# Two graph layers on one core: weight remainders on GpSimd, a second bank of reaches copied by ScalarE, column maxima spread as three 16-bit parts

## The diff under test

- `turn_reach` makes one bank of reaches in place of two. ScalarE's new `reach_far` copies it into the second bank with 128 nodes' worth added; `near_rows` waits for that.
- `spread_max` was one float32 matmul of a matrix of ones with a diagonal matrix that VectorE built. VectorE now splits the four maxima of a partition into three bf16 parts, and 12 bf16 matmuls of 128 columns add the parts up.
- `column_max` is an elementwise maximum of two halves in place of a reduction over a transposed view.
- The five weight remainders are computed by GpSimd, not VectorE.
- In query block 1 the masked copy of step 4 moves ahead of the shift of step 3.
- The order of the calls on SyncE, VectorE, ScalarE and TensorE is another one throughout the first 400 us.

```diff
# GpSimd: constants, and the remainders of the weights (VectorE's w_low(0..4) are gone)
-            nc.gpsimd.memset(step[:], float(P)).then_inc(consts_ready, 1)
-            nc.gpsimd.memset(ones[:], 1.0).then_inc(consts_ready, 1)
+            pool.wait_ge(consts_ready, 1)
+            nc.gpsimd.tensor_copy(one_b[:], ident[:]).then_inc(consts_ready, 1)
...
+            for n in range(5):
+                pool.wait_ge(w_loaded[n], 16)
+                pool.wait_ge(w_hi[n], 16)
+                nc.gpsimd.tensor_tensor(w_split[n][1], w_f[n], w_split[n][0], ALU.subtract).then_inc(w_lo, 1)
...
             pool.wait_ge(b_loaded, 32)
             pool.wait_ge(w_lo, 2)
             with pool.Fori(0, NB) as b:
                 post(b)
# VectorE: the maxima
-                nc.vector.tensor_reduce(col_max, run_max.rearrange("p u i -> p i u"), axis=AX.X,
-                                        op=ALU.max).then_inc(colmax_ready, 1)
+                nc.vector.tensor_tensor(col_max, run_max[:, 0, :], run_max[:, 1, :], ALU.max).then_inc(colmax_ready, 1)
...
-                nc.vector.tensor_tensor(diag_max, ident[:].unsqueeze(1).to_broadcast([P, E, P]),
-                                        max_col.unsqueeze(2).to_broadcast([P, E, P]),
-                                        ALU.mult).then_inc(diag_ready, 1)
+                order.mark(nc.vector.tensor_copy(parts[:, 0, :], max_col))
+                order.wait()
+                order.mark(nc.vector.tensor_tensor(rest[:, 0, :], max_col, parts[:, 0, :], ALU.subtract))
+                order.wait()
+                order.mark(nc.vector.tensor_copy(parts[:, 1, :], rest[:, 0, :]))
+                order.wait()
+                nc.vector.tensor_tensor(parts[:, 2, :], rest[:, 0, :], parts[:, 1, :],
+                                        ALU.subtract).then_inc(diag_ready, 1)
...
-                if i is 1 and g is 2:
-                    add_mask(i, 3, 1, 3)
+                if i is 1 and (g is 2 or g is 3):
+                    add_mask(i, g + 1, (g + 1) // 2, (g + 1) % 4)
                 if probs:
                     shift(i, g)
                 if scores:
-                    if not (i is 1 and isinstance(g, int) and 1 <= g <= 3):
+                    if not (i is 1 and isinstance(g, int) and 1 <= g <= 4):
                         add_mask(i, g, jb, r)
# ScalarE: the second bank
+            def reach_far(b):
+
+                act.wait_ge(reach_turned, b)
+                nc.scalar.activation(far[:, 1, :], far[:, 0, :], ACT.Copy, scale=1.0,
+                                     bias=P * PICK * PICK_BYTE).then_inc(far_ready, 1)
...
-                act.wait_ge(reach_turned, b)
+                act.wait_ge(far_ready, b)
# TensorE: turn_reach and spread_max
-                nc.tensor.matmul(far[:, 1, :], step[:].to_broadcast([P, P]), ident16[:].unsqueeze(1).to_broadcast([P, E, P]),
-                                 start=True, stop=False, skip_group_check=True)
-                for u in range(2):
-                    for q in range((b - 1) % 2 * E, (b - 1) % 2 * E + E):
-                        last = nc.tensor.matmul(far[:, u, q % E * P:(q % E + 1) * P],
-                                                spread[:, q:q + 1].to_broadcast([P, P]), ident16[:],
-                                                start=(u == 0), stop=True, skip_group_check=True)
+                for q in range((b - 1) % 2 * E, (b - 1) % 2 * E + E):
+                    last = nc.tensor.matmul(far[:, 0, q % E * P:(q % E + 1) * P],
+                                            spread[:, q:q + 1].to_broadcast([P, P]), ident16[:],
+                                            start=True, stop=True, skip_group_check=True)
...
-                nc.tensor.matmul(mc, ones[:], diag_max.rearrange("p e q -> p (e q)"), start=True,
-                                 stop=True).then_inc(max_spread, 1)
+                for e in range(E):
+                    for n in range(3):
+                        last = nc.tensor.matmul(mc[:, e * P:(e + 1) * P], parts[:, n, e:e + 1].to_broadcast([P, P]),
+                                                one_b[:], start=(n == 0), stop=(n == 2))
+                last.then_inc(max_spread, 1)
# one stretch of the new orders: ScalarE's first stage
-            ln0_std(0)
             near_first(8)
             near_first(9)
-            ln0_h(0)
             near_first(10)
             near_first(11)
-            ln0_std(2)
+            ln0_std(0)
             near_first(12)
             near_first(13)
-            ln0_h(1)
+            ln0_h(0)
...
# and SyncE's: the columns of adj before the x of the same time
             load_rows(0)
+            load_cols(0, 1)
             load_x(0)
             load_x(1)
-            load_cols(0, 1)
```

More of the change, by code:

```diff
@@ L99, in two_layers @@
         ident16 = sb("ident16", [P, P], F16)
-        step = sb("step", [P, 1], F16)
-        ones = sb("ones", [P, P], F32)
+        one_b = sb("one_b", [P, P], BF16)
         eps_col = sb("eps_col", [P, 1], F32)
@@ L327, in _ @@
             load_cols1(1)
+            load_rows(3)
             load_cols1(2)
-            load_rows(3)
+            load_cols1(3)
             load_w(0, W1)
@@ L669, in _ @@
             scan(0, 1)
+            pick(0, 0)
             ln0_a(0)
-            pick(0, 0)
+            pick(0, 1)
+            scan(0, 2)
             ln0_b(0)
+            pick(0, 2)
             ln0_a(2)
@@ L683, in _ @@
             ln0_b(4)
-            pick(0, 3)
+            pick(0, 4)
             scan(1, 1)
+            scan(1, 2)
+            scan(2, 0)
             split_h(3)
             ln0_a(6)
+            pick(0, 5)
+            scan(2, 1)
             split_h(4)
             ln0_b(6)
[L690 to L694, removed]
+            pick(0, 6)
             scan(2, 2)
@@ L705, in _ @@
             split_h(7)
+            pad_rows(1)
             scan(4, 0)
-            pad_rows(1)
-            w_low(0)
+            scan(4, 1)
             hid_low(0)
+            scan(4, 2)
+            scan(5, 0)
             pick(1, 0)
-            w_low(1)
             pick(1, 1)
             add_selves(1)
-            scan(4, 1)
+            scan(5, 1)
             pick(1, 2)
-            scan(4, 2)
-            scan(5, 0)
-            scan(5, 1)
+            scan(5, 2)
             pick(1, 3)
             pick(1, 4)
-            scan(5, 2)
-            scan(6, 0)
             pick(1, 5)
@@ L737, in _ @@
             scan(8, 0)
+            pad_rows(2)
             scan(8, 1)
-            pad_rows(2)
+            scan(8, 2)
             h_low(0)
-            scan(8, 2)
+            scan(9, 0)
+            scan(9, 1)
             hid_low(1)
             pick(2, 0)
-            scan(9, 0)
+            pick(2, 1)
             q_low(0)
             v_low(0)
-            pick(2, 1)
+            scan(9, 2)
             pick(2, 2)
             add_selves(2)
-            scan(9, 1)
-            scan(9, 2)
             scan(10, 0)
@@ L765, in _ @@
             scan(12, 0)
+            scan(12, 1)
+            h_low(1)
             pad_rows(3)
-            h_low(1)
-            scan(12, 1)
             scan(12, 2)
+            scan(13, 0)
+            scan(13, 1)
+            hid_low(2)
             pick(3, 0)
-            scan(13, 0)
-            hid_low(2)
+            q_low(1)
+            scan(13, 2)
             pick(3, 1)
+            v_low(1)
+            scan(14, 0)
             pick(3, 2)
-            q_low(1)
             pick(3, 3)
             add_selves(3)
[L778 to L785, removed]
             scan(14, 1)
@@ L788, in _ @@
             scan(15, 0)
+            pick(3, 4)
+            scan(15, 1)
+            scan(15, 2)
+            pick(3, 5)
+            pick(3, 6)
+            pick(3, 7)
             add_residual(2)
-            scan(15, 1)
+            pad_rows(4)
             scale_h(2)
-            scan(15, 2)
             scan(16, 0)
             scan(16, 1)
-            pad_rows(4)
-            h_low(2)
             scan(16, 2)
             scan(17, 0)
+            pick(4, 0)
+            h_low(2)
+            pick(4, 1)
+            scan(17, 1)
             hid_low(3)
-            pick(4, 0)
-            scan(17, 1)
+            pick(4, 2)
+            pick(4, 3)
             q_low(2)
-            v_low(2)
-            pick(4, 1)
-            pick(4, 2)
             scan(17, 2)
[L807 to L810, removed]
             pick(4, 4)
             add_selves(4)
+            v_low(2)
             pick(4, 5)
@@ L815, in _ @@
             pick(4, 7)
-            add_residual(3)
+            scan(18, 0)
+            scan(18, 1)
+            scan(18, 2)
             scan(19, 0)
-            scale_h(3)
             scan(19, 1)
@@ L821, in _ @@
             scan(20, 0)
+            add_residual(3)
+            scan(20, 1)
+            scale_h(3)
             pad_rows(5)
-            h_low(3)
-            scan(20, 1)
             scan(20, 2)
             scan(21, 0)
+            scan(21, 1)
```

(154 more changed lines are left out.)

154 lines of the change are left out of this document (67 added, 87 removed).

## What the kernel has to compute

```python
h = relu(layernorm(x))
_, idx = top_k(adj.astype(float32), 16)
hidden = h + h[idx].sum(axis=1) / 16
x = x + relu(hidden @ W1 + b1) @ W2 + b2        # W1 256x512, W2 512x256

h = relu(layernorm(x))
q, k, v = h @ Wq.T, h @ Wk.T, h @ Wv.T          # 256 wide
scores = where(adj.T, q @ k.T, -1e30)
x = x + where(adj.T, softmax(scores, axis=1), 0) @ v
```

## Where the time went without the edit

| | us |
|---|---|
| time, median of 3 runs | 1104.84 (1101.03 to 1104.91) |
| time of the profiled execution | 1101.69 |
| its span | 1099.7 |
| TensorE busy in the span | 1071.3 (97%) |
| VectorE busy | 883.6 (80%) |
| ScalarE busy | 682.1 (62%) |
| GpSimd busy | 369.4 (34%) |
| TensorE busy in 0 to 60 / 60 to 120 / 120 to 180 / 500 to 600 us | 47.79 / 56.85 / 60.00 / 99.48 |
| TensorE's granted clock in 460 to 500 / 500 to 600 us | 0.96 / 1.00 |
| VectorE L593, a remainder of a weight, 128x1024 / 128x512 | 1.22 / 0.68 each |
| GpSimd L491, a subtraction of 128x1024; L475, of 128x512 | 2.32; 1.39 each |
| VectorE L938, two 128x512 float32 operands; a 128x4 operation | 0.69; 0.16 each |
| TensorE waiting on ScalarE's L1059 in 0 to 130 us | 5.7 |

### One profiled run, no edit

The page is one execution under the profiler, slowest core; times in us unless marked ns, Lnnn a source line. Parts: engine busy times, 40 slices in busy tenths (PEclk is TensorE's granted clock), DMA queues, the critical chain, the costliest instruction groups (busy, mean ns, idle before and its releaser), DMA issues.

```text
span 1099.7 us, 19913 instructions
## 1 busy us (share of the span) xinstructions
PE 1071.3 (97%) x6997; PEld 672.4 (61%) x6997; DVE 883.6 (80%) x990; ACT 682.1 (62%) x733; POOL 369.4 (34%) x193
## 2 busy tenths in 40 slices
PE   6989999999999999999999999999999999999998
PEld 2355655565555655556666666666666666666687
DVE  7989887985874358987898898888888888889891
ACT  7986976878677345465546556455465466465474
POOL 2031111301022010254345345344345344445475
PEclk9999999999999999999999999999999999999999
DMA  9732451523511212101002002002002002002010
GB/s 341 194 125 96 154 172 60 171 97 116 190 40 58 77 41 95 39 29 29 20 20 86 27 21 86 19 29 82 23 24 80 19 29 86 19 29 67 0 39 20
DMA packets 68314, 81.06 MB, mean 74 GB/s; under 512 B 4144, under 2 KB 52144, under 8 KB 68272
## 3 DMA queue, kind: packets, MB, share of 16 engines
q1 hardware_dynamic: 26864, 50.74, 13.8%
q10 hardware_dynamic: 39792, 28.84, 8.1%
q0 software_dynamic: 1616, 0.92, 0.6%
HBM read 68.81 MB, written 12.58 MB: 74 GB/s over the span
## 4 chain that ended last, share of the span: by engine, by line
issue 66%; POOL 23%; PE 6%; ACT 2%; DVE 1%; POOLq 1%; DMA 0%; SPq 0%; DVEq 0%; ACTq 0%
POOL region L491 18%; POOL region L475 3%; POOL region L472 2%; PE ps L1535 2%; PE ps L1806 1%; PE ps L1808 1%; PE ps L1807 1%; ACT v_lo L1045 1%; ACT region L1059 1%; ACT region L1050 0%; DMA region<-in_adj 0%; POOLq L490 0%; DVE region L599 0%; DVE region L516 0%; PE ps L1474 0%
## 5 line engine op out<-in xcount | busy, mean ns | idle before, releaser
L491 POOL TENSOR_TENSOR region<-region 128x1024 f16<-128x1024 f32 x128 | 297.1, 2323 | 394.2 <-ACT region L1431 394.1
L1430 ACT ACTIVATE region<-region 128x1024 f16 (+1 forms) x128 | 135.4, 1057 | 285.0 <-DVE region L945 278.9
L1806 PE MATMUL ps<-v_hi,region 128*128 (+1 forms) x1024 | 280.1, 274 | 0.8 <-POOL region L491 0.8
L1808 PE MATMUL ps<-v_hi,region 128*128 (+1 forms) x1024 | 279.4, 273 | 0.0
L1807 PE MATMUL ps<-v_lo,region 128*128 (+1 forms) x1024 | 278.8, 272 | 0.0
L1787 PE MATMUL ps<-region,kT_hi 128*128 (+1 forms) x1024 | 263.7, 380 | 5.4 <-DVE region L910 5.4
L1535 PE MATMUL ps<-region 128*128 128x512 fp8e4 (+4 forms) x1216 | 227.9, 345 | 1.0 <-DVE region L549 1.0
L910 DVE SCALAR_TENSOR_TENSOR region<-region,ps 128x512 f32 (+2 forms) x256 | 168.8, 681 | 56.0 <-PE ps L1787 53.9
L923 DVE TENSOR_TENSOR region<-region 128x1024 f32<-128x1024 f32 x112 | 178.3, 1592 | 19.6 <-DVE region L910 15.2
L1535 PEld LDWEIGHTS ps<-region 128*128 128x128 f16 x1216 | 110.3, 98 | 108.0 <-issue 1.4
L1787 PEld LDWEIGHTS ps<-region,kT_hi 128*128 (+1 forms) x1024 | 100.1, 98 | 107.8 <-issue 12.2
(11 more groups left out here) (120 smaller groups left out, 1045.7 us busy)
## 6 DMA issues: line engine op xcount, KB each, us to landing
region<-in_adj_cols SPq DMA_DIRECT2D x64, 256.0 KB, 4.7
region<-in_adj ACTq DMA_DIRECT2D x64, 256.0 KB, 2.7
region<-in_adj SPq DMA_DIRECT2D x28, 512.0 KB, 3.6
x_scratch<-region ACTq DMA_DIRECT2D x8, 512.0 KB, 2.6
q_scratch<-region ACTq DMA_DIRECT2D x8, 512.0 KB, 3.7
region<-q_scratch SPq DMA_DIRECT2D x8, 512.0 KB, 4.3
region<-x_scratch SPq DMA_DIRECT2D x8, 512.0 KB, 3.5
region<-in_x ACTq DMA_DIRECT2D x7, 512.0 KB, 3.7
```

What stands on the lines that cost most here:

```text
L491: nc.gpsimd.tensor_tensor(p_lo[:, slot], p_f[:, slot % 2], p_hi[:, slot], ALU.subtract).then_inc(p_ready, 1)
L1430: nc.scalar.activation(p_hi[:, slot], place, ACT.Exp)
L1806: nc.tensor.matmul(acc[:, e, 0:D + 1], hi, v_hi[:, tile, 0:D + 1], start=first, stop=False)
L1808: last = nc.tensor.matmul(acc[:, e, 0:D + 1], lo, v_hi[:, tile, 0:D + 1], start=False, stop=final)
```

## A guess before measuring

TensorE was taken to bound nearly all of the span; 3.1 (reaches) + 1.6 (spreads) + 3 (column maximum) + 1.5 (step 4's masks) + 1 (orders) = 10.2 us, from 1104.8 to 1094.6; predicted 1095 us, between 1087 and 1102.

## On the chip

About level: a run takes 0.48% more time than it did.

The changed kernel took 1109.21 us (median of 5 runs, 1105.75 to 1110.24), the kernel before, timed beside it, 1102.25 us (5 runs, 1101.03 to 1104.91). The ratio is 1.0048 with a 95% interval of 1.003 to 1.0065: slower by about half a per cent, where 1095 us was forecast. The times of both kernels spread by 4 us from run to run, and the longer ones show a lower granted clock (0.990 to 0.992 in the three longest of the changed kernel, 0.997 in the two shortest).

What follows compares the result with a forecast made beforehand.

Steps and rivals of the forecast that it cites:

- the weight remainders: Weight remainders moved from VectorE to GpSimd: about 4.5 us of VectorE work, off TensorE's path, so no gain counted.
- The rival in the prediction: New orders stall first 120 us, GpSimd's remainders delaying activation remainders: up to 18 us more, 1112 us; slower 0.08.
- The orders: First 60 us, TensorE idle for 12: columns and masks ahead of the layer norm, counted as 1 us gained.
- Matmuls removed: On TensorE: 7 reaches give back 3.1 us and 8 spreads of the maxima 1.6 us.
- ScalarE's copy: Between a reach and its masks: some 0.6 us, hidden behind 5 us of projections on TensorE.
- The column maximum: At 8 attention seams: elementwise maximum 0.69 us for a 1.235 us reduction, up to 0.55 each, counted as 3 us gained.
- Step 4's masks: In the attention: moving the masks takes about 1.5 us of the 5.4 us of waits for masked copies.

## Afterwards

### Why the prediction was wrong

The prediction said 1095 us, between 1087 and 1102, and faster at 0.74; the changed kernel took 1109.21 us beside 1102.25, and the ratio of 1.0048 (1.003 to 1.0065) puts it on the slower side. Some words first: a "reach" is a number per query, turned by TensorE in `turn_reach`, from which ScalarE makes the masks of its picked neighbours; a "seam" is the change from one query block of the attention to the next; a "remainder" is what a 16-bit copy of a float32 tensor leaves over.

**The main cause: the weight remainders on GpSimd hold up VectorE in the first stage.** The prediction counted moving them as work off VectorE and "off the path", worth nothing either way, because TensorE bounds nearly all of the span. That is the step that failed first and cost most: by the prediction's own figures TensorE is idle for 12 of the first 60 us, so in that stage the waits set the time. GpSimd computes the remainders at 32 to 45 us, while VectorE is on TensorE's path with the layer norm of all nodes. VectorE's operations with two inputs in SBUF, the on-chip memory that both engines read, wait for GpSimd there: a scan of 2.35 us took 4.09, an operation on 16 numbers per partition 1.79 us instead of 0.17. TensorE idled 4.94 us for a remainder of h and ran its next matmuls at the lower clock, 1.4 us more. The kernel before with this part alone took 1107.76 us beside 1102.90, ratio 1.0033 (1.0012 to 1.0053), although VectorE had 4.3 us less to do. The changed kernel with GpSimd's remainders held back until h is split took 1105.27 us, ratio 1.0020 (1.0009 to 1.0031), and the wait of 4.94 us was gone. The comparison that leaves out when the clock first rose is the distance from TensorE's first sum of neighbours to its first reach, and from there to the first projection of q:

| kernel | sum to reach, us | reach to projection, us |
|---|---|---|
| before | 42.67 | 45.83 |
| before, remainders on GpSimd | 48.93 | 44.22 |
| changed | 46.43 | 45.88 |
| changed, GpSimd's remainders held back to 59.5 us | 41.23 | 50.43 |
| changed, remainders on VectorE | 41.79 | 52.58 |

So the early remainders cost 5.2 us in the new orders and 6.3 in the old ones, more than all the matmuls that the change removes (4.7 us by the prediction). In the old orders 1.6 us of it come back in the second distance, where VectorE has no remainders to do any more. Not all of the cost is the remainders' own: GpSimd's first addition of a bias to x waits for two of them, so it came early as well, and beside it a VectorE operation of 0.17 us took 2.32 in the kernel before with this part alone. The prediction priced GpSimd's operations (8.8 us by the rows of others like them; they took 12.2) and never asked what VectorE runs meanwhile. The trace of the kernel before could have told: six of its 28 scans of the second half of a row tile take 2.96 to 3.18 us in place of 2.35, all six beside a GpSimd operation.

**The rival in the prediction.** It had the new orders stall the first 120 us, with GpSimd's remainders standing ahead of GpSimd's own later work, and end at 1112 us. The stage was right. The mechanism that it gave the remainders was not: the remainders were done at 45 us, long before that work was wanted. They hurt through VectorE. That the orders stall TensorE is borne out for one stretch, as follows.

**The orders.** They were counted as 1 us gained. With GpSimd out of the way the new orders cover that first distance 1.4 us sooner (41.23 against 42.67), but the collision, moved to 59.5 to 70.6 us, took back more: TensorE waited 5.09 us for the aggregate's remainder. With the remainders on VectorE instead, where I put them, the kernel took 1109.95 us. In the changed kernel itself, where the remainders are done by 45 us, the stretch from the first reach to the first projection of q can be held against the kernel before with remainders on GpSimd, where they are done by then too: 45.88 us against 44.22, though the change takes two times 0.44 us of matmuls out of it. TensorE waits 4.3 us there with the new orders (2.85 for the aggregate's remainder, 1.49 for the padding that VectorE counts) and 1.9 with the old ones. So by the traces the orders win 1.4 us in the first stretch and lose 2.5 in the second. No run had the new orders alone. Later, between the first and the seventh projection of q, they bring nothing: 271.79 us with them, 271.57 with the old orders and the same matmuls removed.

**Matmuls removed.** Taking matmuls of the reaches and of the spread maxima from TensorE was counted as 4.7 us gained. Right in mechanism, and the sizes on TensorE held: a reach takes 0.23 us in place of 0.66, and a steady seam is 0.2 us shorter (the prediction's 0.44 and 0.20). By themselves these parts made the kernel before faster: 1100.90 us beside 1102.84, ratio 0.9978 (0.9965 to 0.9992), 2.4 us. What was missed is that part of the reach's gain turned into waits for VectorE's remainders: of the 2.2 us of five reaches 1.2 were left, with 0.9 us of new waits. ScalarE's copy, 0.59 us, took no wait of TensorE's with it in that trace, as predicted.

**The column maximum.** Counted as 3 us gained, from 1.235 us for the reduction against 0.69 for an operation on two tensors of that size. That price was taken from an operation that didn't meet GpSimd. It held at six of the eight seams (0.69 us); at the second and the last the operation met GpSimd and took 2.50 us, so that its mean is 1.14 us and the reduction's 1.23. And of the six, five had nothing to win, as TensorE has scores of the next block to do meanwhile: they shortened by the 0.2 us of the spread alone. Only at the first did TensorE's wait fall, from 1.1 to 0.6 us. At the last, with no scores left, it waited 2.39 us where it had waited 1.1. With the reduction put back (1105.78 us, ratio 1.0031, 1.0017 to 1.0045) the wait there was 1.13 and the changed kernel's last matmul came 0.6 us earlier. The second fault of this step is a misread row. The 2.3 us of TensorE's waits for the column maximum are two waits of about 1.1 us, at the first and the last seam, and not a wait at each of eight; the 4.5 us are waits of the weight loads, which run beside the matmuls. At the six seams between, TensorE's matmuls wait for no maximum in either kernel, so two times 0.55 us was the most that this step could win.

**Step 4's masks.** The masked copy moved ahead of the shift was counted as 1.5 us gained. The earlier copy needs a mask that ScalarE has not yet flipped, VectorE stood 2.73 us, and TensorE's longest wait in that block went from 2.44 to 3.38 us. With the copy put back it was 2.43, the block was 1.1 us shorter, and the kernel took 1104.92 us, ratio 1.0026 (1.0012 to 1.0041).

**The sum of the profiled executions:** +5.2 us to the first projection of q (1.4 of it because the clock rose later), -0.9 to the seventh, -0.6 to the first seam, +0.9 in the block of step 4, -1.0 over the next six seams, +1.1 at the last, -0.2 after it: +4.5. What stays open is how much of the 3 to 4 us between the shorter and the longer executions of one kernel is the change's: the longer ones show the lower clock, and the changed kernel was traced in a shorter one. One place is seen in the changed kernel with remainders on VectorE, traced at 1110.45 us and a clock of 0.992. Behind the wait of 2.38 us for the maximum at the last seam its clock fell (0.57 from 1051 to 1055 us):

```profile
1051.40 1.11 PE L1832 MATMUL ps<-ident,region 128*128 128x128 f32 x4 [2.38 <-DVE region L928]
```

From this turning of the maxima to their spread it took 4.79 us there and 3.12 in the changed kernel's trace, where the same matmuls took 0.66 us and the clock stayed high behind a wait of 2.39 us. That the longer executions of the changed kernel lose their time in this way isn't shown.

The Trainium skill, "GPSIMD Engine Reference", section "Key points", names the contention with VectorE instructions that have two SBUF inputs, and adds that VectorE is about twice as fast for elementwise work. The traces agree with both: a subtraction of 128x1024 float32 to 16 bits took VectorE 1.22 us and GpSimd 2.32 us in the mean of 128, and the two of this form among the moved remainders took 3.02 us in the mean beside VectorE.

### What to carry to other kernels

Work moved to GpSimd isn't taken off VectorE if both then read SBUF at the same time: look at what VectorE runs in that stretch, count its operations with two SBUF inputs, and ask whether TensorE waits for one of them. Ask too which later work of GpSimd waits for the moved one, as it comes early with it. Read from a row of waits how many they are, before multiplying a gain by the number of seams. A price from a row holds for the neighbours that the row had; an operation that reads one tensor and is slower alone (1.23 us against 0.69) can be the faster one beside GpSimd. And a call moved ahead in an engine's order needs its inputs that early: look for the producer's place in its own queue first.

### What was not expected of the hardware

- The length of a VectorE operation says little about what the collision costs it: 128x8 took 2.32 us in place of 0.17 (beside a GpSimd addition of 2.36 us that had begun 0.07 us earlier), 128x16 1.79 in place of 0.17. GpSimd's own operations grew as well, a 128x512 remainder to 2.10 us (three of them, mean) from 1.39.
- The clock's first rise moved between executions of nearly the same first instructions: the counting matmuls go from 0.43 to 0.22 us apart at 6.7 us in the kernel before, at 9.5 in the changed one and at 12.7 in the kernel before with remainders on GpSimd. In the last of these they fall back to 0.43 us between 20.2 and 23.1 us, after a wait of 2.89 us which the kernel before also has and behind which its clock stays high. One profile of each kernel can differ by 3 us for that alone, so the distances above are taken from the first sum on.
- The same kernel's times went with its granted clock over 25 runs of the kernel before: 1100.39 to 1101.89 us at 0.998 in the eight shortest, 1106.89 us at 0.995 in the longest.
